# A state-space chain moved wholly onto VectorE, with its taps taken in pairs from two recurrences

**Profiler page.** One profiled execution on the slowest core, in us unless ns is written; L12 is line 12 of the kernel. 1 busy time (PEld: TensorE's weight loads), 2 busy tenths in 40 slices (PEclk: granted clock), 3 DMA queues, 4 the chain that ended last, 5 costly groups with the idle time before them and its releaser, 6 DMA issues.

```text
span 87.5 us, 1554 instructions
## 1 busy us (share of the span) xinstructions
PE 69.3 (79%) x362; PEld 53.5 (61%) x362; DVE 69.7 (80%) x411; ACT 51.2 (58%) x151; POOL 32.4 (37%) x118
## 2 busy tenths in 40 slices
PE   4979999959978999686685586399956799999820
PEld 4957886729367359566565375284932269999710
DVE  0299994979993899989969999899999857699410
ACT  5430077766490379986546839996778558631400
POOL 6950248686400548290077444200141524100000
PEclk9999999999999999999999999999999655899995
DMA  1999950000000000000000000000000000000120
GB/s 29 321 341 371 394 123 4 0 0 0 0 7 0 0 0 7 0 0 0 0 0 0 0 7 0 4 0 0 0 0 0 0 0 0 0 0 11 60 69 6
DMA packets 2252, 3.84 MB, mean 44 GB/s; under 512 B 256, under 2 KB 896, under 8 KB 2240
## 3 DMA queue, kind: packets, MB, share of 16 engines
q1 hardware_dynamic: 2240, 3.71, 12.8%
HBM read 3.44 MB, written 0.26 MB: 42 GB/s over the span
## 4 chain that ended last, share of the span: by engine, by line
PE 42%; ACT 21%; DVE 10%; POOL 9%; issue 7%; DMA 6%; SPq 1%; POOLq 0%; DVEq 0%; ACTq 0%
ACT sign_out L580 10%; PE ps_h L1174 9%; DMA xt<-x_t 6%; PE ps_h L1188 5%; PE ps_q L1277 5%; PE ps_z L1301 5%; PE ps_c L1225 3%; PE ps_t L1263 3%; PE ps_z L1188 3%; PE ps_c L1319 2%; PE ps_q L1319 2%; POOL coef L418 2%; ACT rt L585 2%; ACT g L610 2%; ACT L595 1%
## 5 line engine op out<-in xcount | busy, mean ns | idle before, releaser
L1174 PEld LDWEIGHTS ps_h<-warm 128*128 128x128 f32 x140 | 20.3, 228 | 5.6 <-issue 2.7
L1174 PE MATMUL ps_h<-warm 128*128 128x128 f32 x140 | 21.6, 317 | 2.4 <-POOL warm L354 1.3
L904 DVE MAX8 cand<-below 128x8 f32<-128x32 f32 (+2 forms) x72 | 15.1, 224 | 0.0
L1277 PE MATMUL ps_q<-piwt,rt 128*128 128x256 f32 x32 | 8.0, 392 | 4.1 <-ACT rt L585 4.1
L418 POOL TENSOR_SCALAR coef<-rates,gsum 128x5 f32<-128x5 f32 x10 | 4.2, 424 | 15.8 <-ACT g L610 9.3
L1225 PE MATMUL ps_c<-xn_t,tap_diag 128*128 128x256 f32 (+13 forms) x40 | 8.7, 364 | 0.9 <-ACT tap_diag L505 0.8
L1277 PEld LDWEIGHTS ps_q<-piwt,rt 128*128 128x128 f32 x32 | 5.7, 189 | 5.6 <-ACT rt L585 5.0
L891 DVE SCALAR_TENSOR_TENSOR below<-g,ranked 128x512 f32<-128x512 f32 x8 | 6.0, 747 | 3.2 <-POOL ranked L440 3.1
L1225 PEld LDWEIGHTS ps_c<-xn_t,tap_diag 128*128 128x128 f32 x40 | 6.5, 189 | 2.7 <-ACT tap_diag L505 2.1
L942 DVE SCALAR_TENSOR_TENSOR r<-g,thr 128x512 f32<-128x512 f32 (+1 forms) x9 | 6.0, 680 | 0.0
L1301 PE MATMUL ps_z<-oiwt,agg_t 64*128 64x512 f32 x8 | 5.2, 752 | 0.9 <-ACT agg_t L603 0.9
(11 more groups left out here) (180 smaller groups left out, 167.8 us busy)
## 6 DMA issues: line engine op xcount, KB each, us to landing
xt<-x_t SPq DMA_DIRECT2D x6, 256.0 KB, 5.4
piwt<-piw_t SPq DMA_DIRECT2D x1, 512.0 KB, 7.4
wt<-w_t SPq DMA_DIRECT2D x1, 384.0 KB, 3.7
ipt<-ip_t SPq DMA_DIRECT2D x1, 256.0 KB, 6.1
ops<-op SPq DMA_DIRECT2D x1, 256.0 KB, 6.8
par<-ssm SPq DMA_DIRECT2D x1, 225.5 KB, 2.6
oiwt<-oiw_t SPq DMA_DIRECT2D x1, 128.0 KB, 6.9
out<-o_sb SPq DMA_DIRECT2D x1, 128.0 KB, 1.7
```

The costliest lines, as they stand in the source:

```text
L904: chain[s, t] = step(V.max(out=cands[s][:, t, 8 * q:8 * q + 8], in_=src))
L1174: last = T.matmul(ps_h[:, 0:P], warm[:, 0:P], warm[:, 0:P], start=True, stop=True)
L1277: last = T.matmul(ps_q[t % 2][:, 0:N_PROC], rt[:, t % 2, c * P:(c + 1) * P], piwt[:, c, :], start=(c == 0), stop=(c == N_IN // P - 1))
```

**Old kernel.**

| | before |
|---|---|
| median of 3 runs | 88.72 us (88.49 to 90.0) |
| the profiled execution's own time | 89.35 us |
| its span in the profile | 87.5 us |
| busy, share of the span: TensorE | 69.3 us, 79% |
| VectorE | 69.7 us, 80% |
| ScalarE | 51.2 us, 58% |
| GpSimd | 32.4 us, 37% |
| granted TensorE clock, mean | 0.949 |

**Task.**

```python
L_mat = I * exp(L_param)[:, None, :]
P = einsum('dnk,dkm->dnm', P_left, P_right)      # rank 2
dt = exp(log_dt)
A = (-L_mat + P) * dt[..., None]
M = I - A / 2
dA = solve(M, I + A / 2)
dB = solve(M, (B * dt)[..., None])[..., 0]
def step(state, _):                              # 16 taps are needed
    return einsum('dnm,dm->dn', dA, state), einsum('dn,dn->d', C, state)
h = tok(x)
h = h + conv(layernorm(h), k) + D * layernorm(h)
h = h + ffn(layernorm(h))
```

**Patch.**

`dt` goes into the exponential as a bias (`exp(L + log_dt)`), so that two small products fall away; halves are put into constants. The reciprocal of the determinant multiplies the finished pair `xr` once, in place of the coefficients ahead of it. The products that GpSimd did (`yv`, `a_diag`, `decayed_x`, `decayed_y`) are done by VectorE. The products with `C` and ScalarE's sums are gone: in step k VectorE takes tap 2k-1 as the dot of the adjoint with the state before, and tap 2k as the dot of the adjoint with the present state, so that taps come in pairs during the loop, and one (tap 15) after it. ScalarE makes the diagonals 0 to 14, VectorE the last. The first half of the images takes 7 taps ahead of the second half (4 before). The two inverse square roots of the first norm stand by themselves on GpSimd. The memset of the zeros for TensorE's opening products is split, and there are 12 of these products (10 before).

```diff
-FIRST_TAPS = 4
-WARM = 10
+FIRST_TAPS = 7
+LAST_TAP = TAPS - 1
+WARM = 12
...
-            G.memset(warm[:, :], 0.0).then_inc(s_warm, 1)
+            G.memset(warm[:, 0:P], 0.0).then_inc(s_warm, 1)
+            G.memset(warm[:, P:TOK], 0.0).then_inc(s_warm, 1)
...
-            for k in range(HALF):
-                pool.wait_ge(s_state, k + 1)
-                if k < HALF - 1:
-                    G.tensor_tensor(decayed_x[:, :], a_diag[:, :], states[:, k, :], ALU.mult).then_inc(s_decayed_x, 1)
-                if k:
-                    pool.wait_ge(s_adjoint, k)
-                    G.tensor_tensor(decayed_y[:, :], a_diag[:, :], adjoint[:, (k - 1) % 2, :],
-                                    ALU.mult).then_inc(s_decayed_y, 1)
-                G.tensor_tensor(cs[:, k, :], par[:, C_C:C_C + STATE], states[:, k, :], ALU.mult).then_inc(s_cs, 1)
-                if k in NORM1_AT:
-                    norm1_std(NORM1_AT.index(k))
+            for n in range(2):
+                norm1_std(n)
...
-            A.activation(el[:, :], par[:, C_L:C_L + STATE], ACT.Exp).then_inc(s_exp, 1)
+            A.activation(edt[:, :], par[:, C_L:C_L + STATE], ACT.Exp, bias=par[:, C_DT:C_DT + 1]).then_inc(s_exp, 1)
...
-            def tap(k):
-                act.wait_ge(s_cs, k + 1)
-                A.activation(csum[:, :], cs[:, k, :], ACT.Identity, accum_out=taps[:, k:k + 1]).then_inc(s_tap, 1)
+            def tap_diagonal(k):
+                act.wait_ge(s_tap, k + 1)
                 value = taps[:, k:k + 1]
...
+                A.activation(tap_diag[:, k, :], ident[:, :], ACT.Copy, scale=value).then_inc(s_diag, 1)
...
-            n = step(V.tensor_scalar(hdt[:, :], dt[:, :], 0.5, None, ALU.mult))
-            after_step(n)
-            n = step(V.tensor_scalar(g[:, :], el[:, :], hdt[:, 0:1], None, ALU.mult))
...
+            n = step(V.tensor_scalar(xf[:, :, :], xr[:, :, :], det[:, 2:3], 2.0, ALU.mult, ALU.mult))
+            step(V.tensor_tensor(decayed_y[:, :], a_diag[:, :], c_row, ALU.mult))
...
+            def tap(k, left_, right_, j):
+                dot(taps[:, k:k + 1], left_, right_, j).then_inc(s_tap, 1)
             for k in range(HALF):
                 more_x = k < HALF - 1
+                now, turned = states[:, k, :], adjoint[:, k, :]
                 if more_x:
-                    dve.wait_ge(s_state, k + 1)
-                    done_x = dots(wdot, yv, states[:, k, :], 6)
+                    after_step(state)
+                    dots(wdot, yv, now, 0)
+                    done_x = step(V.tensor_tensor(decayed_x[:, :], a_diag[:, :], now, ALU.mult))
                 if k:
-                    dve.wait_ge(s_adjoint, k)
-                    done_y = dots(udot, xf, adjoint[:, (k - 1) % 2, :], 2)
+                    after_step(adjoint_at)
+                    dots(udot, xf, turned, 2)
+                    step(V.tensor_tensor(decayed_y[:, :], a_diag[:, :], turned, ALU.mult))
+                done_y = steps[0]
                 (half_x, half_y, states and adjoint as before, with these two between them)
+                if k:
+                    tap(2 * k - 1, turned, states[:, k - 1, :], 4)
+                tap(2 * k, turned if k else c_row, now, 5)
...
-            for k in range(HALF, TAPS):
-                dot(taps[:, k:k + 1], adjoint[:, (HALF - 1) % 2, :], states[:, k - HALF, :],
-                    k - HALF).then_inc(s_late_tap, 1)
-            for k in range(DVE_DIAG, TAPS):
-                V.tensor_scalar(tap_diag[:, k, :], ident[:, :], taps[:, k:k + 1], None,
-                                ALU.mult).then_inc(s_late_diag, 1)
+            n = step(dot(taps[:, LAST_TAP:TAPS], adjoint[:, HALF, :], states[:, HALF - 1, :], 4))
+            after_step(n)
+            V.tensor_scalar(tap_diag[:, LAST_TAP, :], ident[:, :], taps[:, LAST_TAP:TAPS], None,
+                            ALU.mult).then_inc(s_last_diag, 1)
...
+            pe.wait_ge(s_warm, 2)
             T.matmul(ps_c[:, :], warm[:, 0:P], warm[:, :], start=True, stop=False).then_inc(s_opened, 1)
```

More of the change, by code:

```diff
@@ L49 @@
 SSM_COLS = 7 * STATE + 3
-NORM1_AT = (1, 3)
-DVE_DIAG = 12
-FIRST_TAPS = 4
-WARM = 10
+FIRST_TAPS = 7
+LAST_TAP = TAPS - 1
+WARM = 12
 WARM_LAYER = (4, 6, 8, 6)
@@ L115, in build @@
         ones_col = sb("ones_col", [P, 1])
-        el = sb("el", [P, STATE])
+        edt = sb("edt", [P, STATE])
         dt = sb("dt", [P, 1])
-        hdt = sb("hdt", [P, 1])
-        g = sb("g", [P, STATE])
         g_plus = sb("g_plus", [P, STATE])
@@ L127, in build @@
         vx = sb("vx", [P, 4])
[L128 to L131, removed]
+        two_minus = sb("two_minus", [P, 4])
+        det = sb("det", [P, 3])
         xs = sb("xs", [P, 2, STATE])
+        xr = sb("xr", [P, 2, STATE])
         xf = sb("xf", [P, 2, STATE])
@@ L135, in build @@
         junk = sb("junk", [P, 8, STATE])
-        bdot = sb("bdot", [P, 2])
         half_bdot = sb("half_bdot", [P, 2])
@@ L144, in build @@
         states = sb("states", [P, HALF, STATE])
-        adjoint = sb("adjoint", [P, 2, STATE])
-        cs = sb("cs", [P, HALF, STATE])
-        csum = sb("csum", [P, STATE])
+        adjoint = sb("adjoint", [P, HALF + 1, STATE])
         taps = sb("taps", [P, TAPS])
@@ L228, in build @@
         s_pool = sem("s_pool")
[L229 to L235, removed]
         s_tap = sem("s_tap")
-        s_late_tap = sem("s_late_tap")
+        s_tap0 = sem("s_tap0")
         s_diag = sem("s_diag")
-        s_late_diag = sem("s_late_diag")
+        s_last_diag = sem("s_last_diag")
         s_opened = sem("s_opened")
@@ L502, in _ @@
             A.activation(gelu_junk[:, :], tiny[:, :], ACT.Gelu).then_inc(s_gelu_table, 1)
-            def diagonal(k, value):
-                A.activation(tap_diag[:, k, :], ident[:, :], ACT.Copy, scale=value).then_inc(s_diag, 1)
-            def tap(k):
-                act.wait_ge(s_cs, k + 1)
-                A.activation(csum[:, :], cs[:, k, :], ACT.Identity, accum_out=taps[:, k:k + 1]).then_inc(s_tap, 1)
+            def tap_diagonal(k):
+                act.wait_ge(s_tap, k + 1)
                 value = taps[:, k:k + 1]
                 if k == 0:
-                    act.wait_ge(s_tap, 1)
-                    A.activation(tap0[:, :], taps[:, 0:1], ACT.Identity,
-                                 bias=par[:, C_D:C_D + 1]).then_inc(s_tap, 1)
+                    A.activation(tap0[:, :], value, ACT.Identity, bias=par[:, C_D:C_D + 1]).then_inc(s_tap0, 1)
+                    act.wait_ge(s_tap0, 1)
                     value = tap0[:, :]
-                act.wait_ge(s_tap, k + 2)
-                diagonal(k, value)
+                A.activation(tap_diag[:, k, :], ident[:, :], ACT.Copy, scale=value).then_inc(s_diag, 1)
             def embedded(n):
@@ L542, in _ @@
             embedded(0)
-            tap(0)
+            tap_diagonal(0)
             squares(0)
-            tap(1)
+            tap_diagonal(1)
+            embedded(1)
             normed(0)
-            embedded(1)
+            tap_diagonal(2)
             normed_t(0)
             squares(1)
-            tap(2)
+            tap_diagonal(3)
+            tap_diagonal(4)
             normed(1)
-            tap(3)
+            tap_diagonal(5)
             normed_t(1)
[L554 to L558, removed]
+            for k in range(6, LAST_TAP):
+                tap_diagonal(k)
             act.wait_ge(s_ipc_z, 1)
@@ L721, in after_step, with dot @@
                 dve.wait_ge(s_dve, n)
-            def dot(out_, u, v, j):
-                return V.scalar_tensor_tensor(out=junk[:, j, :], in0=u, scalar=1.0, in1=v, op0=ALU.mult,
+            def dot(out_, u, v, j, scale=1.0):
+                return V.scalar_tensor_tensor(out=junk[:, j, :], in0=u, scalar=scale, in1=v, op0=ALU.mult,
                                               op1=ALU.mult, accum_out=out_)
+            c_row = par[:, C_C:C_C + STATE]
             dve.wait_ge(s_par, 16)
+            dve.wait_ge(s_exp, 1)
+            n = step(V.tensor_scalar(g_plus[:, :], edt[:, :], 0.5, 1.0, ALU.mult, ALU.add))
+            step(V.tensor_scalar(g_minus[:, :], edt[:, :], -0.5, 1.0, ALU.mult, ALU.add))
+            after_step(n)
+            n = step(V.reciprocal(ig[:, :], g_plus[:, :]))
             dve.wait_ge(s_exp, 2)
-            n = step(V.tensor_scalar(hdt[:, :], dt[:, :], 0.5, None, ALU.mult))
             after_step(n)
-            n = step(V.tensor_scalar(g[:, :], el[:, :], hdt[:, 0:1], None, ALU.mult))
-            after_step(n)
[L737 to L741, removed]
             for i in range(2):
-                n = step(V.scalar_tensor_tensor(out=xu[:, i, :], in0=pl[:, i, :], scalar=hdt[:, 0:1], in1=ig[:, :],
+                n = step(V.scalar_tensor_tensor(out=xu[:, i, :], in0=pl[:, i, :], scalar=dt[:, 0:1], in1=ig[:, :],
                                                 op0=ALU.mult, op1=ALU.mult))
@@ L746, in _ @@
                                             in1=ig[:, :], op0=ALU.mult, op1=ALU.mult))
```

(92 more changed lines are left out.)

**Forecast.** Bound: making the taps, then a convolution block waiting for tap 7's diagonal. Convolution was to end near 24.8 us, 2.9 us earlier, less 0.2 us for late diagonals: 88.7 - 2.7 = 86.0 us, between 85.0 and 87.6 us.

**After the run.** The kernel now needs 3.1% less time.

| | before | changed |
|---|---|---|
| median | 89.16 us (88.49 to 90.0) | 86.22 us (85.96 to 86.41) |
| ratio, 95% interval | | 0.969 [0.961, 0.978] |
| the profiled execution's own time | 89.35 us | 85.96 us |
| its span | 87.5 us | 84.2 us |
| granted TensorE clock, mean | 0.949 | 0.959 |

The change makes the kernel faster by about 3%. In the two profiles above that is 27.71 and 24.37 us.

A forecast was written before the change was run, and what follows sets the result against it.

The forecast's parts named there:

- The end of the convolution: End of TensorE's convolution: forecast near 24.8 us, 2.9 us earlier than the 27.69 us read before.
- The loop itself gains nothing: VectorE's loop: 43 dots, 14 products and 30 updates make 14.6 us, against 14.5 us before.
- The earlier start is worth about 0.6 us net: Ahead of VectorE's loop: dropped products and earlier start gain about 0.9 us, products from GpSimd cost about 0.3 us.
- Only tap 15 is left, the others were convolved as they came: Tail after the loop: about 0.3 us for tap 15's dot, 0.35 us for its diagonal, 0.3 us on TensorE.
- The 0.2 us for late diagonals on ScalarE: ScalarE's diagonals: 0.2 us taken off the 2.9 us gain in case they come late.
- TensorE's clock fall while it was fed tap by tap: TensorE during the convolution: a lower clock would eat part of the gain; no size given.
- The way to a slower kernel: VectorE's loop: if dots are slow by its own doing, 43 at 0.28 us add 5.6 us, about 91.5 us; slower 0.07.

**Why the prediction was right, and where its reasons were not.**

The kernel went from 88.7 us (the median of before in the later runs; 89.2 us beside the changed kernel) to 86.2 us; 86.0 us was forecast. The main cause of the outcome: the taps come out of the loop in pairs, so that TensorE convolves most of them while the recurrences run, instead of having nine taps left, which take 2.99 us, when the loop is over. With the whole change but the taps late, as before, the kernel took 87.73 us and the convolution ended at 25.64 us of the span; with the pairs it took 86.22 us and the convolution ended at 24.37 us. That is half of the 2.5 us that the end of the convolution gained.

The parts add up at the end of the convolution, in profiles with an equally fast embedding: 26.88 us before; 26.39 us with the shorter arithmetic ahead of the loop alone (0.5 us); 25.64 us with the whole chain on VectorE, the sums of products with C gone from GpSimd and ScalarE, the longer opening, and late taps (0.75 us more); 24.37 us with the pairs (1.27 us more). The sum is 2.5 us; the medians of before and after show 2.5 to 2.9 us (88.7 or 89.2 to 86.2 us). Each mark is that of one execution, and the kernel before with the longer opening alone had it at 26.60 us, so the two smaller terms are uncertain by some 0.3 us. By the medians (87.8 and 87.7 us) the middle term does not stand out from the scatter.

That the forecast came so near is in part luck, for two errors offset each other. The end of the convolution was put 0.4 us too late (24.8 us against 24.37, and 0.2 us more was taken off for late diagonals), but the end in the kernel before was read as 27.69 us from an execution that was 0.8 us later than a usual one (26.88 us).

Point by point:

- "The loop itself gains nothing": the size was right, the reading was not. 14.6 us were worked out from dots at 0.15 us and updates at 0.20 us, and the new loop takes 14.44 us. But the 14.5 us of before that this was set against came from an execution whose embedding was slow (4.56 us for its first half) and held the loop for 1.12 us through GpSimd. In a second profile of the same kernel the embedding took 2.83 us, the wait was 0.28 us and the loop 13.7 us. The new loop is thus 0.8 us longer than the usual one: it took in 15 dots of taps and 14 products, and lost the waits for GpSimd and the dots that GpSimd slowed.
- "The earlier start is worth about 0.6 us net": it is 1.0 us (first dot at 8.80 us against 9.81). Half or a little more is the arithmetic, for alone it brought the dot to 9.31 us; the rest goes with GpSimd's absence, for with the products on GpSimd ahead of the loop gone too it came at 8.84 us. The prediction priced the products taken over and not the slowing that left with them.
- "Only tap 15 is left, the others were convolved as they came": half right. The tail that was added up behind the loop (dot, diagonal and last product of tap 15, 0.95 us) was there and measured 1.13 us (23.24 to 24.37 us), and the last product did wait for VectorE's diagonal, by some 0.05 us: its weights were loaded 0.16 us after the ones before, against 0.11 us where the diagonal lay ready. But the other taps were not convolved as they came. TensorE can start the second half of the images only when their normalized tokens are there, and from then it needs 6.87 us without a gap for 21 products of two passes each, five of which the first half still lacks. The diagonal of tap 7 was done at 18.47 us, and its product started at 21.41 us. With the two diagonal products of each step given back to GpSimd, VectorE's last diagonal came 0.06 us earlier, TensorE's stream began 0.22 us later, and the convolution ended 0.18 us later: there TensorE led. The two chains are level, and a faster chain on VectorE alone would gain hardly anything; the prediction had only one of them.
- The 0.2 us for late diagonals on ScalarE was not needed: its last one, for tap 14, was done at 23.44 us, and TensorE loaded its weights at 23.65 us. Nor did TensorE's clock fall while it was fed tap by tap: the granted clock was 1.00 up to the end of the convolution.
- The way to a slower kernel (dots slow by VectorE's own doing, 91.5 us) is refuted. Dots in a row stand 0.14 to 0.15 us apart in the new loop; in the run that gave products back to GpSimd, the dots that it multiplied beside were followed only after 0.26 to 0.28 us. The Trainium skill, "SBUF — State Buffer", section "Who interferes with whom", says that a VectorE instruction with two SBUF inputs contends with a GpSimd instruction that reads SBUF. The trace agrees, by 0.11 to 0.13 us for a dot.
- That the chain is now wholly on VectorE is not what pays in the loop. With its 14 products back on GpSimd the kernel took 86.3 us against 86.2, and the loop 14.3 us against 14.44: the 2.0 us that they cost VectorE and the 1.9 us that they cost it from GpSimd, in stretched dots and waits, cancel.
- The longer opening of TensorE pays nothing that can be measured: 85.94 us without it, and 88.67 us with it alone on the kernel before (ratio 0.997 [0.993, 1.001]).

What stays open: why the embedding was slow in one execution. Its weight loads took 0.34 us against 0.19 while the granted clock in those rows reads 1.00 (2.4 GHz). TensorE had been idle for 0.82 us before; but in the run of the changed kernel with the shorter opening it had been idle for 0.91 us, and the same loads took 0.19 us. And only the shorter arithmetic, the late taps, the opening and the loop's products were tried by themselves; the new order of the first 7 taps and of ScalarE's work was not, and went back together with the late taps.

**What to carry to other kernels.**

When a recurrence feeds another engine, ask first when its outputs come and not only when it ends: taking products from both ends of two recurrences as they go put about 0.9 us of dots more into the loop, and the consumer still ended 1.27 us earlier. Before pricing a loop from one trace, look whether a wait in it was inherited from an unusual stage elsewhere; here 0.8 us of the old loop were. After predicting that a tail vanishes, add up what the consuming engine still has to do from its own latest input: here that sum ended within 0.05 us of the producer's chain.

**What the hardware showed that was not expected.**

Moving a small product of 128x64 fp32 from GpSimd to VectorE cost nothing that shows: on VectorE it takes 0.14 us, and on GpSimd (0.32 us there) it costs VectorE about as much, 1.9 us over 14 products, by stretching the dots beside it and by short waits. And the time behind the convolution varies more than expected with the granted clock, for the same work: 61.1 us in an execution with a mean clock of 0.98 (85.42 - 24.32 us, the changed kernel with the shorter opening), 63.0 us in one with 0.93 (88.64 - 25.64 us, with late taps).
